# Normalisations a stage ahead, batched routing, W2 stationary, and keys ahead of AV in a two-layer tower

### Which function is being tuned?

```python
h = tokens(x)                                    # [128, 64, 64]
h = h + relu((sigmoid(8 * q @ k.T) @ v) @ Wo)    # 8 heads, q, k, v of layernorm(h)
# ffn, on layernorm(h), which it normalises once more
logits = einsum('bsd,de->bse', xn, Wr) + br
top_vals, top_idx = top_k(logits, 2)
w = softmax(top_vals)
for e in range(8):                               # all experts on all tokens
    g = gelu(xn @ W1[e] + b1[e])                 # 64 -> 128
    y = y + (g @ W2[e] + b2[e]) * w_full[..., e, None]   # 128 -> 64
h = h + y
h = h + softmax_attention(layernorm(h))          # single head, batch norm
h = h + dense_experts(layernorm(h))              # softmax weights over 8 experts
```

### What does the change do?

Four things change together. (1) `norms_at` says which normalisation starts in which iteration; its scaling is one iteration later, and its turn two. Norms 0 to 11 (of attention) fall in the token stage, all of the expert stage's by its first iteration, the softmax attention's in the expert stage. Buffers are four deep; the scaling of the first two kinds goes to ScalarE, and all turned chunks stay in full-size `x16all` and `x32all`. (2) The router runs for four chunks at once, its steps spread over four iterations; the expert weights are turned, stored to DRAM, and read back by 64-partition broadcasts. (3) The down-projection holds W2 stationary: two experts side by side on the output's partitions, bias added and weights multiplied in one VectorE operation, the pair halves folded by TensorE. (4) The next chunk's keys (`att_q`) are computed before `att_av`.

```diff
-LN_STEPS = (2, 7, 2, 2)
+LN_STEPS = (4, 9, 2, 2)
+BATCH = 4
+def norms_at(t):
+    if t < 0:
+        return [2 * t + 12, 2 * t + 13] if t >= -6 else []
+    if t < 2:
+        return [12 + 2 * t, 13 + 2 * t]
+    if t < CHUNKS:
+        return [CHUNKS + t - 2]
+    if t == CHUNKS:
+        return [2 * CHUNKS - 2, 2 * CHUNKS - 1]
+    return [CHUNKS - 1 + t] if t <= 2 * CHUNKS else []
+def scales_at(t):
+    return norms_at(t - 1)
+def turns_at(t):
+    return norms_at(t - 2)
...
+    ring.plan("att", 0, ATT_Q)
     for c in range(CHUNKS):
-        ring.plan("att", c, ATT_Q + ATT_V + ATT_S)
+        ring.plan("att", c, ATT_V + ATT_S)
+        if c + 1 < CHUNKS:
+            ring.plan("att", c + 1, ATT_Q)
...
         @block.sync
+            def store_weights(b):
+                sp.wait_ge(wt_ready, b + 1)
+                sp.dma_start(wT_dram[BATCH * b:BATCH * b + BATCH].rearrange("c e (t n) -> (c e t) n", t=CT), wtT[:, :]
+                             ).then_inc(wt_stored, 16)
+                sp.wait_ge(wt_stored, 16 * (b + 1))
+            def spread_weights(c):
+                for k in range(PAIRS):
+                    if c >= 2:
+                        ring.wait_emptied(sp, Chunk(c - 2, c % 2, c - 2, False), "down", f"k{k}")
+                    for e2 in (0, 1):
+                        sp.dma_start(bw[64 * e2:64 * e2 + 64, c % 2, k, :], wT_dram[c, 2 * k + e2].partition_broadcast(D)
+                                     ).then_inc(bw_loaded[c % 2][k], 16)
...
         @block.gpsimd
+            def expert_sum(ck, k):
+                y = prod[:, ck.u]
+                ring.wait_emptied(pool, ck, "down", f"k{k}")
+                if k > 1:
+                    pool.wait_ge(tree_step, ck.c * 3 + k - 1)
+                nc.gpsimd.tensor_tensor(y[:, 0, :], y[:, 0, :], y[:, k, :], ALU.add).then_inc(tree_step, 1)
...
         @block.scalar
+            def scale(n):
+                stage, c = norm_of(n)
+                act.wait_ge(ln_step, ln_base(n) + LN_STEPS[stage])
+                if n >= 4:
+                    act.wait_ge(n_split, n - 3)
+                    act.wait_ge(x32_ready, min(n - 3, CHUNKS))
+                for t in range(CT):
+                    dst, src = xn[:, t, n % 4, 0, :], h[:, c * CT + t, :]
+                    if stage == 0:
+                        dst, src = xn[:, t, n % 4, :, :], bc(src.unsqueeze(1), [P, 2, D])
+                    last = nc.scalar.activation(dst, src, ACT.Identity,
+                                                bias=shift[:, n % 4, t:t + 1], scale=rstd[:, n % 4, t:t + 1])
+                last.then_inc(n_scaled, 1)
...
         @block.vector
             for g in range(GROUPS):
+                for n in norms_at(g - GROUPS):
+                    statistics(n)
                 tok_h(g)
+                for n in turns_at(g - GROUPS):
+                    x32_out(n, bank[5])
...
+            def weigh(ck, k):
+                if k == 0 and has(ck, -2):
+                    dve.wait_ge(folded, ck.c - 1)
+                dve.wait_ge(ring_full, ring.filled(ck, "down", f"k{k}"))
+                dve.wait_ge(bw_loaded[ck.u][k], 32 * (ck.c // 2 + 1))
+                v.scalar_tensor_tensor(out=prod[:, ck.u, k, :], in0=bank_of(ck, "down", f"k{k}")[:, :],
+                                       scalar=cols[:, 48 + k:49 + k], in1=bw[:, ck.u, k, :], op0=ALU.add, op1=ALU.mult
+                                       ).then_inc(dve_emptied, 1)
...
         @block.tensor
+            def attention_body(ck):
+                turns = turns_at(ck.c)
+                late_x32 = len(turns) == 2
+                att_v(ck)
...
+                att_scores(ck)
...
+                if has(ck, 1):
+                    att_q(later(ck, 1))
...
+                att_av(ck)
...
-            def moe_down(ck, t):
-                ring.wait_free(pe, ck, "down", f"t{t}")
-                for e in range(E):
-                    last = fmm(bank_of(ck, "down", f"t{t}")[:, D * e:D * e + D], gbuf[:, ck.u, e, P * t:P * t + P],
-                               w2[:, e, :])
-                last.then_inc(ring_full, 1)
+            def moe_down(ck, k):
+                ring.wait_free(pe, ck, "down", f"k{k}")
+                for e2 in (0, 1):
+                    last = fmm(bank_of(ck, "down", f"k{k}")[64 * e2:64 * e2 + 64, :], w2[:, 2 * k + e2, :],
+                               gbuf[:, ck.u, 2 * k + e2, :])
+                last.then_inc(ring_full, 1)
+            def moe_fold(ck):
...
+                for t in range(CT):
+                    last = fmm(bank[7][:, 256 + D * t:256 + D * t + D], prod[:, ck.u, 0, P * t:P * t + P], fold)
+                last.then_inc(folded, 1)
```

More of the change, by code:

```diff
@@ L70, with norm_of, routed, routing @@
 PREP_AT = (1, 2, 3, 4, 5, 6)
-LN_STEPS = (2, 7, 2, 2)
-RT_TANH = 13
-RT_STEPS = 18
+LN_STEPS = (4, 9, 2, 2)
+RT_TANH = 12
+RT_STEPS = 17
+BATCH = 4
+TOKEN_TURNS = 8
+def norm_of(n):
+    return n // CHUNKS, n % CHUNKS
+def norms_at(t):
[12 more added lines that the diff above has]
+    return norms_at(t - 2)
+def routed(t):
+    for m in range(CHUNKS):
+        if MOE_NORM_OF[m] + 3 == t:
+            return [k for k in range(CHUNKS) if MOE_NORM_OF[k] + 3 == t]
+    return []
+def routing(t):
+    b, part = (t - ROUTE_FROM) // BATCH, (t - ROUTE_FROM) % BATCH
+    return (b, part) if 0 <= b < CHUNKS // BATCH else (None, part)
+MOE_NORM_OF = [m + 2 for m in range(CHUNKS - 2)] + [CHUNKS, CHUNKS]
+ROUTE_FROM = 9
 GATE_SHIFTED = 4
@@ L97, in has @@
 def has(ck, n, tail=2):
-    assert not ck.looped or n <= tail and n >= -2
+    assert not ck.looped
     return ck.looped or 0 <= ck.c + n < CHUNKS
@@ L499, in _ @@
             load_images(3)
-            first, each = 14, 6
+            first, each = 15, 6
             assert len(LATE_LOADS) <= first + (GROUPS - 4) * each
@@ L585, in low_part, with norms @@
                                         ALU.subtract).then_inc(n_split, 1)
+            def norms(t):
+                for n in norms_at(t):
+                    roots_of(n)
+                for n in scales_at(t):
+                    low_part(n)
+            for g in range(GROUPS):
+                if g == PREP_AT[1]:
+                    pool.wait_ge(prep_dve, PRODUCTS_MAX)
+                    max_over_partitions(0, 2)
+                if g == PREP_AT[3]:
+                    pool.wait_ge(prep_dve, EPS_ADDED)
+                    inverse_root(s12[:, :, :], s12[:, :, :]).then_inc(prep_pool, 1)
+                norms(g - GROUPS)
@@ L588, in attention_body @@
             def attention_body(ck):
-                roots_of(ck.c + 2, ck.u, 0 if has(ck, 2) else 1)
+                norms(ck.c)
                 pool.wait_ge(av_relu, ck.c + 1)
@@ L592, in attention_body @@
                                         ).then_inc(att_added, 1)
[L594 to L601, removed]
+                if ck.c == 0:
                     pool.wait_ge(prep_dve, WMAX_READY)
                     max_over_partitions(2, len(SEGS))
-            all_chunks(pool, attention_and_prep)
@@ L608, in expert_sum @@
-            def expert_sum(ck):
+            all_chunks(pool, attention_body)
+            def expert_sum(ck, k):
                 y = prod[:, ck.u]
[L611 to L623, removed]
@@ L643, in _ @@
+            def moe_body(ck):
+                expert_sum(ck, 1)
+                expert_sum(ck, 2)
+                for n in norms_at(ck.c + CHUNKS):
+                    roots_of(n)
+                for n in scales_at(ck.c + CHUNKS):
+                    low_part(n)
+                    if n >= 2 * CHUNKS:
+                        add_x(n)
+                expert_sum(ck, 3)
             all_chunks(pool, moe_body, 4)
-            expert_sum(Chunk(CHUNKS - 1, 1, CHUNKS - 1, False))
             def soft_body(ck):
-                if has(ck, 3, 4):
-                    roots_of(ck.c + 2 * CHUNKS + 3, 1 - ck.u, 2)
+                for n in norms_at(ck.c + 2 * CHUNKS):
+                    roots_of(n)
+                for n in scales_at(ck.c + 2 * CHUNKS):
+                    low_part(n)
+                    add_x(n)
@@ L718, in copy_z, with high_part, norms, x16_out @@
                      bank[1][0:R, :].rearrange("c (b o i) -> c o b i", b=GROUP, o=4)).then_inc(z_copied, 1)
+            def high_part(n):
+                act.wait_ge(n_scaled, n + 1)
+                wait_if(act, x16_turned, n - 3)
+                copy(xcat[:, n % 4, :, 0:D], xn[:, :, n % 4, 0, :]).then_inc(n_hi, 1)
+            def scale(n):
+                stage, c = norm_of(n)
+                act.wait_ge(ln_step, ln_base(n) + LN_STEPS[stage])
[9 more added lines that the diff above has]
+                last.then_inc(n_scaled, 1)
+            def norms(ns):
+                for n in ns:
+                    scale(n)
+                for n in ns:
+                    high_part(n)
+            def x16_out(n, bk):
+                c = n % CHUNKS
+                act.wait_ge(x16_turned, n + 1)
```

(138 more changed lines are left out.)

599 lines of the change are left out of this document (250 added, 349 removed).

### What did one profiled run look like?

One profiled execution on the slowest core, in us unless ns is written; L12 is line 12 of the kernel. 1 busy time (PEld: TensorE's weight loads), 2 busy tenths in 40 slices (PEclk: granted clock), 3 DMA queues, 4 the chain that ended last, 5 costly groups with the idle time before them and its releaser, 6 DMA issues.

```text
span 742.2 us, 15543 instructions
## 1 busy us (share of the span) xinstructions
PE 602.5 (81%) x5863; PEld 401.1 (54%) x5863; DVE 481.4 (65%) x1553; ACT 340.6 (46%) x621; POOL 313.6 (42%) x462
## 2 busy tenths in 40 slices
PE   2699695999999879999999999677771345899997
PEld 0254463666666648777777778565550234433332
DVE  3135375655555847787877888798958775466654
ACT  1011062565555565555554554344423576544452
POOL 8000112222222445776767576766632786230000
PEclk9969787999999989999999999867755555799999
DMA  9664200000000000000000000000000000000101
GB/s 174 131 142 100 72 2 1 2 2 3 1 3 2 2 1 1 3 1 1 1 1 1 2 1 1 2 2 1 3 2 0 0 1 1 1 22 21 24 21 29
DMA packets 34961, 14.53 MB, mean 20 GB/s; under 512 B 31996, under 2 KB 33336, under 8 KB 34888
## 3 DMA queue, kind: packets, MB, share of 16 engines
q1 hardware_dynamic: 34024, 12.84, 8.4%
q0 software_dynamic: 864, 0.71, 0.5%
HBM read 9.35 MB, written 4.19 MB: 18 GB/s over the span
## 4 chain that ended last, share of the span: by engine, by line
PE 46%; DVE 19%; issue 16%; POOL 13%; ACT 3%; DMA 2%; SPq 1%; POOLq 0%; DVEq 0%; ACTq 0%
PE bank L1428 41%; POOL rstd L538 6%; DVE xn L1102 5%; DVE st L1086 3%; DVE late L1214 2%; DVE mv L1090 2%; DMA stage<-in_x_dram 2%; POOL xcat L584 1%; PE bank L1542 1%; DVE lg L1181 1%; POOL rstd L566 1%; ACT arena L748 1%; PE bank L1855 1%; SPq L497 1%; DVE lg L1195 1%
## 5 line engine op out<-in xcount | busy, mean ns | idle before, releaser
L1428 PEld LDWEIGHTS bank<-w,arena 128*128 128x128 f32 x1024 | 124.4, 194 | 6.8 <-issue 0.3
L1428 PE MATMUL bank<-w,arena 128*128 128x64 f32 x1024 | 123.6, 275 | 0.0
L793 ACT ACTIVATE arena<-bank,b1c,wscale 128x512 f32<-128x512 f32 x128 | 92.3, 775 | 44.5 <-PE bank L1428 44.3
L1428 PE MATMUL bank<-x,whi 128*128 128x512 f16 (+1 forms) x256 | 86.6, 385 | 4.7 <-ACT arena L793 4.7
L538 POOL TENSOR_TENSOR rstd<-rstd,minus_half 128x4 f32<-128x4 f32 x80 | 84.6, 1057 | 6.3
L1428 PE MATMUL bank<-x,wlo 128*128 128x512 f16 (+1 forms) x256 | 86.4, 383 | 0.0
L1110 DVE COPY arena<-bank 128x512 f32<-128x512 f32 x80 | 53.6, 689 | 47.5 <-PE bank L1428 45.5
L1102 DVE TENSOR_SCALAR xn<-h,mv,rstd 128x64 f32<-128x64 f32 (+1 forms) x192 | 68.4, 418 | 22.7 <-POOL rstd L538 18.4
L1542 PE MATMUL bank<-ident,xcat 128*128 128x128 f16 x256 | 30.3, 254 | 63.6 <-POOL xcat L584 63.6
L703 ACT ACTIVATE x<-bank 128x512 f16<-128x512 f16 (+1 forms) x64 | 38.2, 597 | 93.6 <-PE bank L1428 49.3
L1214 DVE TENSOR_TENSOR late<-bank,lg 128x512 f32<-128x512 f32 x64 | 44.0, 687 | 34.0 <-PE bank L1428 34.0
(11 more groups left out here) (230 smaller groups left out, 1188.9 us busy)
## 6 DMA issues: line engine op xcount, KB each, us to landing
stage<-in_x_dram SPq DMA_DIRECT2D x8, 576.0 KB, 6.8
tokens<-late SPq DMA_DIRECT2D x8, 256.0 KB, 2.2
h<-tokens SPq DMA_DIRECT2D x8, 256.0 KB, 3.1
out_dram<-h SPq DMA_DIRECT2D x16, 128.0 KB, 2.0
arena<-in_L_ffn_W_dram SPq DMA_DIRECT2D x2, 256.0 KB
w<-in_L_ffn_W_dram POOLq DMA_DIRECT2D x1, 256.0 KB, 6.8
wo_a<-in_L_attn_Wo_dram SPq DMA_DIRECT2D x2, 128.0 KB, 8.3
arena<-in_L_ffn_W_dram SPq DMA_DIRECT2D x2, 128.0 KB
```

The costliest lines, as they stand in the source:

```text
L793: nc.scalar.activation(gbuf[:, ck.u, e, :], bank_of(ck, "up", f"e{e}")[:, :], ACT.Gelu, bias=b1c[:, e:e + 1], scale=scale_of(wscale, "W1") ...
L1428: return mm(out, lhsT, rhs, start=start, stop=stop)
```

### What were the times without the change?

| | us |
|---|---|
| median of 3 runs | 742.8 (736.81 to 748.95) |
| profiled execution, its own time | 744.03 |
| profiled execution, span | 742.2 |
| PE busy / weight load | 602.5 (81%) / 401.1 (54%) |
| DVE busy | 481.4 (65%) |
| ACT busy | 340.6 (46%) |
| POOL busy | 313.6 (42%) |

### What was expected?

The prediction took TensorE to bound the two large rewritten stages, attention and the expert down-projection. Its sum was 742.8 - 46 - 9 - 12 - 14 + 8 = 670 us; it predicted 669 us, range 640 to 702.

### Faster or slower?

Change in run time: -6.1%.

The changed kernel takes 695.35 us (median of 4 runs, 693.12 to 695.52) against 745.88 us before (median of 4 runs, 736.81 to 750.67); the ratio is 0.9392, 95% interval 0.932 to 0.9465. Two of the runs before (748.95 and 750.67) lie over 1.5% above the fastest and are left out of the ratio; against the other two (736.81 and 742.80) the gain is about 45 us, and not the 50.5 between the medians. The profiled execution took 693.12 us, its span is 691.3 us.

A forecast was written before the change was run, and what follows sets the result against it.

The forecast's parts named there:

- TensorE bounds attention and experts: Two large stages rewritten: TensorE busy 45.7 of 50 us in attention, 1.89 us on each quarter of the expert down-projection.
- 46 us from the expert iterations: Expert stage: a chunk falls from 12.85 us to 9.4 with waits, counted as 16 x 2.9 = 46 us saved.
- 12 from the attention's: Attention: keys ahead of AV and earlier transposes recover half the idle 4.3 us in 50, 12 us over 160.
- 9 from the waits at the start of the expert stage: First expert products: TensorE's 4.7 us wait plus smaller waits around it, 9 us saved through normalisation and routing.
- The down-projection, 4.0 us a chunk less on TensorE: Expert down-projection: stationary W2 takes about 3.6 us a chunk in place of 7.6, removing 4.0 us.
- The fold: Expert down-projection: folding the halves through TensorE returns about 1 us, eight records at 0.118 us.
- The softmax attention, 14 us: Softmax stage, 37.6 of 50 us busy at clock 0.76: loses its statistics, scaling and roots, 14 us saved.
- The token stage, 8 us more: Token stage: the norms moved into it add transposes and waits, 8 us more.
- The broadcast of the weights hidden: Expert stage: weights spread by DMA, 1.05 MB and an estimated 5 us a chunk, hidden under 9.4 us.
- The rival that I named, 17.5 us an iteration for want of weights: Expert stage: spread at only 60 GB/s, chunks wait 17.5 us, 790 us total; slower by over 2% given 0.03.

### Why the prediction had the direction right and the size too large

The forecast was 669 us in a range of 640 to 702, a gain of 73 us; measured were 695.35 us, a gain of 50.5 between the medians. Three stages gained 82 us between them, and the token stage, into which part of the work was moved, gave 31 back. That the total fell inside the range is in part luck: the softmax attention gave 14 us more than forecast, which hid more than half of the 23 us that the token stage took beyond its forecast.

**What made it faster.** Two changes of order and shape on TensorE, each tested by undoing it alone on TensorE. With the next chunk's keys after AV (the product of scores and values) again on TensorE the kernel took 726.4 us, 31.0 more, and an attention iteration 9.17 us in place of 7.91. It took 9.71 before the change, so 0.54 of the 1.80 us gained there come from something else; the transposes that moved into the token stage were not tested alone. The 31.0 us are a cost inside the new kernel, whose other engines kept the new order, and more than the whole attention gained (22.8 us). With W2 moving again in the down-projection it took 721.6 us (one run), 26.3 more, and the expert stage 194.8 us in place of 165.3, close to the 196.6 before the change. The third part, the softmax attention at 55.7 us in place of 83.6, is read from the traces only: its statistics, scalings and transposes are gone from it, and with them 18.2 us in which TensorE stood at 13 of the transposes and waited for GpSimd; VectorE is busy 42.5 of 54 us where it was busy 67.2 of 82, and TensorE's granted clock is 0.87 where it was 0.70. No run took this part out alone. Nor was the batched routing tested alone: before, TensorE waited 13 times in the expert stage for the router's VectorE steps, 8.1 us in all, and no such wait is left.

**TensorE bounds attention and experts: right, nearly so in the experts.** It is busy 49.99 of 50 us in the attention now. In the experts it is busy 46.75 of 50 us (360 to 410 us) and waits 0.69 us an iteration for GpSimd's lower part; with the old down-projection put back it was busy all of 50 us.

**The sum's terms, against the traces.** Three of them were forecast for the attention and the experts: 46 us from the expert iterations, 12 from the attention's, 9 from the waits at the start of the expert stage, 67 in all. Measured were 54.1 us. From the first to the last once-a-chunk addition the experts took 186.19 us and take 145.39, 40.8 less; the attention took 155.21 and takes 140.78, 14.4 less; so the two ends of each stage took 1.1 us more together, where 9 less were forecast. Two of these terms didn't follow from their own premises. An iteration that falls from 12.85 to 9.4 us saves 3.45, not 2.9, and sixteen of them 55 us, not 46; the 12.85 was one iteration, and the mean of fifteen was 12.41. And half of 4.3 idle us in 50 comes to 7 us over 160, not 12. That term counted idle time alone; TensorE's busy time in an attention iteration fell too, from about 8.9 us (45.71 of 50, at 9.71 us) to 7.9.

**The down-projection, 4.0 us a chunk less on TensorE: right in kind, too large by 1.1 us.** I had multiplied the 1.89 us of a row by four, but a row's length reaches into the next product; from start to start a quarter is 1.73 us, 6.9 a chunk. The new quarter is 1.01 us, 4.0 a chunk and not 3.6; the dense stage's row that I went by, 1.94 us for four products, gives 3.9 when it is doubled. The fold costs 0.93 us from start to start, about the 1 us forecast. The iteration came out at 9.69 us against 12.41 before, 2.7 less; the forecast was 9.4. The Trainium skill, page "TensorEngine Tiling (Array Packing)", section "When to Use Tiling", lists this very exchange: where the moving side has at most 64 columns, swap the two sides and use two column tiles. The trace agrees as to the kind: 6.9 us became 4.0, a factor of 1.7.

**Smaller waits at the stage's start, 9 us saved: wrong.** The old wait of 4.7 us at the first expert products became three of 1.56, 0.15 and 2.43 us, the last at the first down-projection. And the schedule starts two norms of the long kind in the first expert iteration, and their two chains hold GpSimd for 8 us. The transposes waited 6.7 us behind them. With the chains taken apart and the other work put between and before them, the kernel took 688.7 us, 6.7 less (in another session; in the traces the expert stage took 156.6 us in place of 165.3).

**The softmax attention, 14 us: the stage took 28 us less.** The forecast named statistics, scaling and roots and put a lump on them, with no sum from rows behind it. The 18.2 us of waits at the transposes, and the clock that rose from 0.70 to 0.87, were not in it.

**The token stage, 8 us more: the step that failed most.** It takes 31.3 us more (the first keys start at 123.2 us, not 91.9). The forecast named transposes and waits and put 8 us on them, with no sum from rows; most of what it costs is order. Every queue runs in program order, so the moved work made a ring through three of them. GpSimd's roots stood behind a maximum and an inverse root that wait for VectorE's weight preparation. TensorE's transposes stood ahead of the group's tokens and waited for GpSimd (9.1 and 7.5 us), ScalarE's scalings stood behind the copy of the second transpose, and that one stood behind the tokens. With GpSimd's two preparations moved behind its norms the kernel took 683.7 us; with ScalarE's scalings moved between the two copies as well, 675.3 us, and the first keys started at 104.3 us. So 20 us (695.35 - 675.31) came back with no work removed; the kernel before read 3.7 us lower beside the last of these kernels, and in the traces the first keys start 18.9 us earlier. The other 12.4 us of this stage (104.3 - 91.9) were not separated further; 6.7 of them are more busy time on TensorE (72.3 us in place of 65.6), and the forecast had 8 for the whole. The Trainium skill, page "PSUM — Partial Sum Buffer", section "Engine vs sequencer instructions", says that the queues of ScalarE, VectorE and GpSimd are strictly first in, first out, and that products start in program order. By that rule an operation is delayed by all that stands ahead of it; these traces agree, with 12.2 us of GpSimd's idle time ahead of that inverse root while norms whose statistics were done at 70.0 us stood behind it until 85.8.

**Clock.** In the token stage TensorE's granted clock is 0.80 of full over the first 100 us (full is 2.4 GHz, the lower level 1.2), and after its idle waits a group's eight products took 4.5 to 6.2 us. From 62 us to the first keys it is 0.75, with the ring opened 0.88, and there two groups in a row took 3.60 us each.

**The broadcast of the weights hidden: right.** 128 transfers of 128 KB landed 3.0 us after issue (the median), and no wait of VectorE's weighing is put down to a DMA. The rival that I named, 17.5 us an iteration for want of weights, did not occur.

### What carries over to other kernels?

Work moved off a critical stage is not free in a stage that has idle engines: list, queue by queue, what it will stand behind and what will stand behind it, and look for a ring. Put the operation that another engine needs next ahead of long chains, and test it by moving one line at a time, since a wait often only changes its place, as it did here from the transposes to the fold. Take the cost of a run of products from start to start of the rows, not from their lengths.

### What did the runs show of the hardware?

The maximum over partitions shows as 0.37 us on GpSimd, but the next operation on that engine, whose input had been ready since 41.9 us, started 6.9 us after its end (54.75 to 62.04). The same gap, 7.3 us, was there with the norms moved ahead of it (next start 62.48, input ready at 55.7). So in these traces the engine goes on much later than the record's end; what fills the gap they don't show.

A 64-column product with W2 moving costs 0.108 us a record here (1.73 us for 16), and a 512-column product with a 64-column stationary side 0.253 us (1.01 us for four), at a granted clock of 1.00 in both: eight times the columns at 2.3 times the time.
